# First-matrix blocks quantised during attention, and a reordered layernorm, in a transformer layer on eight cores

### What is the reference?

```python
# attention: 16 heads, 2048 tokens, width 1024, latent width 256
scores = jnp.clip(jnp.einsum('bhqd,bhkd->bhqk', Q, K), -80.0, 80.0)
scores = jnp.where(causal, scores, -jnp.inf)
weights = jax.nn.softmax(scores / jnp.sqrt(jnp.float32(d_qk)), axis=-1)
attn = jnp.einsum('bhqk,bhkd->bhqd', weights, V)...
x = _layernorm(x + attn @ W_O)

def fake_quant_weight(w, bits=8):
    scale = jnp.max(jnp.abs(w)) / qmax
    return jnp.clip(jnp.round(w / scale), -qmax - 1, qmax) * scale

def qat_lora_linear(x, W, b, A, B):
    return x @ fake_quant_weight(W).T + b + 2 * (x @ A.T) @ B.T

h = gelu(qat_lora_linear(x, W_fc, ...))      # W_fc is 4096 x 1024
x = _layernorm(x + qat_lora_linear(h, W_proj, ...))   # W_proj is 1024 x 4096
```

### What does the change do?

The two scales are made apart: that of the first matrix at unit 140, that of the second where both were. Fourteen blocks of the first matrix (blocks 8 to 21) are fetched from head pairs 4 and 5 on through three buffers, and DVE rounds one at every eighth unit from 160 on and makes it integers three units later. The integers go into memory that holds the values of head pairs that are done, for which the values are now laid out by head pair. The other blocks follow as before, fewer of them during the output projection. The mean's square of the layernorm is taken by ACT straight from PSUM in place of two DVE passes, and the statistics come one step later. After the output projection the last token block's layernorm comes ahead of most of the quantisation. The last two units of each query block are divided differently, PSUM banks of the first feed-forward product are reordered, and in its first tile four low-rank matmuls are issued together, one to each quarter of the rows.

```diff
             units.append((qb, [kt]))
-        units += [(qb, [4 * qb + 3, 4 * qb + 1]), (qb, [4 * qb + 2])]
+        units += [(qb, [4 * qb + 1]), (qb, [4 * qb + 3, 4 * qb + 2])]
     return units
...
     (diagonal(g % NU) > 0) + (width(g % NU) > diagonal(g % NU)) for g in range(NG)))
-SCALE_AT = NG - 26
+SCALE_AT = (140, NG - 26)
...
                 items.append(("next", c + 1, NEXT_AT.index(u)))
-            if NU * c + u == SCALE_AT + 8:
-                items.append(("scale", 0, 0))
+            for m in range(2):
+                if NU * c + u == SCALE_AT[m] + 8:
+                    items.append(("scale", m, 0))
     return items
...
     RSC = [at("RSC%d" % i, [128, 512], F32, 159744 + 2048 * i) for i in range(2)]
+    YW = [at("YW%d" % i, [128, 1024], F32, 155648 + 4096 * i) for i in range(2)]
     UPt = at("UPt", [128, TC], BF16, 172032)
...
     DB = [PSB[5], BIG[:, 512:1024]]
-    UPB = [BK[0], BK[2], BK[3], BK[1], BK[4]]
+    UPB = [BK[0], BK[2], BK[4], BK[3], BK[1]]
     DNB = [BK[4], BK[5], BK[1]]
...
     s_y = sem("s_y")
-    d_qw = [sem("d_qw%d" % i) for i in range(15)]
+    d_qw = [sem("d_qw%d" % i) for i in range(21)]
     s_q1 = sem("s_q1")
...
+    EARLY, EARLY_AT = 14, 160
+    BLOCKS = list(range(8, 22)) + list(range(8)) + list(range(22, 32))
     def piece(k):
         if k < 32:
-            return wFCr[128 * k:128 * k + 128, :], RTF[:, 1024 * k:1024 * k + 1024], 0
+            b = BLOCKS[k]
+            return wFCr[128 * b:128 * b + 128, :], RTF[:, 1024 * b:1024 * b + 1024], 0
         r = (k - 32) % 4
...
                 RTP[(k - 32) // 4][:, 1024 * r:1024 * r + 1024], 3)
-    BUF = [k % 7 for k in range(32)] + [7, 8, 9, 10, 0, 1, 2, 3, 11, 12, 13, 14] + \
-        [k % 4 for k in range(44, NK)]
+    BUF = [4 + k % 3 for k in range(EARLY)] + [k % 7 for k in range(EARLY, 32)] + \
+        [0, 1, 2, 3, 0, 1, 9, 10, 2, 3, 11, 12, 13, 14, 15, 16, 17, 18, 19, 20] + \
+        [k % 4 for k in range(52, NK)]
     USE = [BUF[:k + 1].count(BUF[k]) for k in range(NK)]
-    ON_SCALAR = range(7, 38)
+    RESIDUAL = {9: 16, 11: 24, 15: 32}
+    ON_SCALAR = range(21, 36)
+    ROUND_AT = [3, 4, 5, 6, 7, 8, 9, 11, 12, 13, 14, 19, 20, 21, 22]
     def slot_of(k):
...
             return QX[b - 4][:, :]
-        return XR[1 + (b - 7) // 4][:, 1024 * ((b - 7) % 4):1024 * ((b - 7) % 4) + 1024]
+        if b > 18:
+            return YW[b - 19][:, :]
+        return XR[(1 + (b - 7) // 4) % 3][:, 1024 * ((b - 7) % 4):1024 * ((b - 7) % 4) + 1024]
     def landed(e, k):
...
     def quant_upto(dc):
-        return min(NK, 56 + 3 * dc)
+        return min(NK, 52 + 3 * dc)
...
         else:
-            e.wait_ge(s_sml, 1)
+            e.wait_ge(s_sml, a + 1)
     def heads2(t, a, b):
...
         rotary(1)
+        def maximum(m):
+            e.wait_ge(s_mxr, m + 1)
+            e.dma_start(MXT[0:1, 128 * m:128 * m + 128], MXR[:, m:m + 1]).then_inc(d_mx, 16)
+        def fetch(k):
+            if USE[k] > 1:
+                e.wait_ge(s_q2, k - BUF[:k][::-1].index(BUF[k]))
+            if BUF[k] in RESIDUAL:
+                e.wait_ge(s_xt, RESIDUAL[BUF[k]])
+            e.dma_start(slot_of(k), piece(k)[0]).then_inc(d_qw[BUF[k]], 16)
         for c in range(1, NPAIR - 1):
...
             rotary(c + 1)
-        e.wait_ge(s_mxr, 2)
-        e.dma_start(MXT[0:1, 0:256], MXR[:, 0:2]).then_inc(d_mx, 16)
+            if c == 3:
+                maximum(0)
+            if c in (4, 5):
+                for k in ((0, 1, 2, 3, 4), (5, 6, 7, 8, 9))[c - 4]:
+                    fetch(k)
+        for k in range(10, EARLY):
+            fetch(k)
+        maximum(1)
         e.wait_ge(s_ax, 64)
-        for k in range(NK):
-            if USE[k] > 1:
-                e.wait_ge(s_q2, k - BUF[:k][::-1].index(BUF[k]))
-            if BUF[k] in (7, 11):
-                e.wait_ge(s_xt, 16 if BUF[k] == 7 else 24)
-            e.dma_start(slot_of(k), piece(k)[0]).then_inc(d_qw[BUF[k]], 16)
+        for k in range(EARLY, NK):
+            fetch(k)
         for n in range(8 * NTC):
...
             e.wait_ge(s_clip, CLIPS[g])
+            kts = TILES[u][1]
             for kt, qlo, ext, at in parts(u):
...
                 for i in range(2):
-                    o = D * kt + 64 * (2 * c + i)
+                    o = 2048 * c + 128 * kt + 64 * i
                     e.matmul(OB[n % 2][64 * i:64 * i + 64, lq:lq + ext], VP[:, o:o + 64],
                              PTB[g % NPT][:, 512 * i + at:512 * i + at + ext],
-                             start=first, stop=last)
+                             start=first, stop=last and kt == kts[-1])
             for kt, qlo, ext, at in parts(u):
...
                                   PTB[g % NPT][:, 512 * i + at:512 * i + at + ext],
-                                  start=first, stop=last)
+                                  start=first, stop=last and kt == kts[-1])
             mm.then_inc(s_pv, 1)
...
             else:
-                e.wait_ge(s_mx1, 16)
-                e.matmul(PSD[j % 2][:, 0:6], ONERF[0:1, :], MX1[0:1, 32:38], start=True,
-                         stop=True).then_inc(s_smm, 1)
+                e.wait_ge(s_mx1, 8 * a + 8)
+                e.matmul(PSD[j % 2][:, 0:3], ONERF[0:1, :], MX1[0:1, 32 + 3 * a:35 + 3 * a],
+                         start=True, stop=True).then_inc(s_smm, 1)
         for g in range(NG - LAG, NG):
...
         def adapt(nb):
...
                 e.wait_ge(d_ad, 16 * 4)
-                e.wait_ge(s_l1, 6)
+                e.wait_ge(s_l1, 3)
             e.wait_ge(s_xt, 8 * nb + 8)
...
         def up(t, oc):
...
             if t == 0:
-                e.wait_ge(s_q2, oc + 1)
+                e.wait_ge(s_q2, BLOCKS.index(oc) + 1)
             if oc == 0:
...
                     e.wait_ge(s_y, 32)
-            if t and oc in (3, 4):
-                e.wait_ge(s_pa, 8 * t - 5 + oc)
-            elif oc == 4:
+            if t and oc == 2:
+                e.wait_ge(s_pa, 8 * t - 1)
+            elif oc == 2:
                 e.wait_ge(s_sub, 24)
...
             if t:
-                lhs, rhs = BSF[:, 128 * q:128 * q + 128], UZ[r][:, o:o + TC]
-            else:
-                rows = slice(32 * r, 32 * r + 16)
-                lhs, rhs = BSF[rows, 128 * q:128 * q + 128], UO[rows, o:o + TC]
-            e.matmul(UPB[oc % 5][:, 0:TC], lhs, rhs, start=False, stop=True).then_inc(s_fc, 1)
+                e.matmul(UPB[oc % 5][:, 0:TC], BSF[:, 128 * q:128 * q + 128], UZ[r][:, o:o + TC],
+                         start=False, stop=True).then_inc(s_fc, 1)
+            elif r == 3:
+                for j in range(4):
+                    rows = slice(32 * j, 32 * j + 32)
+                    e.matmul(UPB[(oc - 3 + j) % 5][:, 0:TC], BSF[rows, 128 * q:128 * q + 128],
+                             UO[rows, 0:TC], start=False, stop=True).then_inc(s_fc, 1)
         def down(t, dc):
...
             for f in range(32):
-                if dc == 0 and f >= 30:
+                if dc == 0 and f >= 28:
                     e.wait_ge(s_gelu, 32 * t + f + 1)
...
                     totals(t - 1)
-            e.wait_ge(s_gelu, 32 * t + 30)
+            e.wait_ge(s_gelu, 32 * t + 28)
             down(t, 0)
...
             e.activation(RD[n % 2][:, :], RD[n % 2][:, :], AF.Exp, scale=-1.0).then_inc(s_rd, 1)
+        def mean_square(nb):
+            e.wait_ge(s_st1, 8 * nb + 8)
+            if nb >= 2:
+                e.wait_ge(s_xt, 8 * nb - 8)
+            e.activation(RSC[nb % 2][:, :], BK[4 + 2 * (nb % 2)][:, 0:512],
+                         AF.Square).then_inc(s_l1c, 1)
         def deviation(nb):
             rsc = RSC[nb % 2]
-            e.wait_ge(s_l1, 2 * nb + 2)
+            e.wait_ge(s_l1, nb + 1)
             e.activation(rsc[:, :], rsc[:, :], AF.Ln).then_inc(s_l1n, 1)
...
             elif kind == "v":
-                o = D * (4 * nb + m // 2) + 512 * (m % 2)
-                e.copy(VP[:, o:o + 512], bank[:, 0:512]).then_inc(s_eva, 1)
+                e.copy(VP[:, :].rearrange("p (c k x) -> p c k x", c=8, k=16)[
+                    :, 4 * (m % 2):4 * (m % 2) + 4, 4 * nb + m // 2, :],
+                    bank[:, 0:512].rearrange("p (c x) -> p c x", c=4)).then_inc(s_eva, 1)
             elif kind == "pq":
...
             nb, ds = s // 8, s % 8
-            if s in (10, 18, 26):
-                deviation((s - 10) // 8)
             y = XR[nb % 3][:, 512 * ds:512 * ds + 512]
...
             e.activation(YQ[s % 2][:, :], y, AF.Square).then_inc(s_sq1, 1)
-            if s >= 3:
-                round_piece(s + 4)
+            if s in (9, 17, 25):
+                mean_square((s - 9) // 8)
+            if s in (10, 18, 26):
+                deviation((s - 10) // 8)
+            if s in ROUND_AT:
+                round_piece(ON_SCALAR[ROUND_AT.index(s)])
+        mean_square(3)
         deviation(3)
-        round_piece(36)
-        round_piece(37)
         def deviations(t):
...
         def integers(k):
             if k in ON_SCALAR:
```

(71 more changed lines are left out.)

### What did one profiled run look like?

The page is one execution under the profiler, slowest core; times in us unless marked ns, Lnnn a source line. Parts: engine busy times, 40 slices in busy tenths (PEclk is TensorE's granted clock), DMA queues, the critical chain, the costliest instruction groups (busy, mean ns, idle before and its releaser), DMA issues.

```text
span 1065.9 us, 23346 instructions; the slowest of 8 cores (1062.7 to 1065.9 us)
## 1 busy us (share of the span) xinstructions
PE 969.9 (91%) x8170; PEld 661.7 (62%) x8170; DVE 583.2 (55%) x1179; ACT 657.9 (62%) x954; POOL 60.1 (6%) x113
## 2 busy tenths in 40 slices
PE   4898888888898888998699899999999999999995
PEld 1343444444444444443257688888888888888884
DVE  4457787877888877779986502405042230603214
ACT  1346999999999999798753153444525444353541
POOL 4000111110111101100000000000000000000000
PEclk9998999999999999999999899999999999999998
DMA  9921333333454427887546200001000000100002
GB/s 134 173 90 40 109 121 112 118 121 109 134 148 127 139 80 229 232 275 234 178 158 217 101 1 15 28 2 41 2 26 16 11 31 2 36 6 26 17 11 70
DMA packets 35440, 99.05 MB, mean 93 GB/s; under 512 B 4544, under 2 KB 12992, under 8 KB 34944
## 3 DMA queue, kind: packets, MB, share of 16 engines
q0 software_dynamic: 15504, 52.96, 18.6%
q1 hardware_dynamic: 19824, 44.60, 13.0%
HBM read 97.54 MB, written 8.39 MB: 99 GB/s over the span
## 4 chain that ended last, share of the span: by engine, by line
PE 62%; DVE 12%; ACT 10%; issue 9%; DMA 6%; POOL 1%; DVEq 0%; ACTq 0%; SPq 0%; POOLq 0%
PE PSD L730 15%; PE PS L751 15%; PE PSD L568 8%; ACT PT L832 7%; PE PSD L751 5%; DMA WUK<-wUK 4%; PE PS L730 3%; DMA STG<-wPRr 2%; DVE QK L1058 2%; PE PSD L580 2%; PE PSD L738 2%; ACT RD L800 2%; PE BIG L599 2%; PE BIG L605 2%; DVE XA L1037 1%
## 5 line engine op out<-in xcount | busy, mean ns | idle before, releaser
L832 ACT ACTIVATE PT<-PSD 128x1024 bf16<-128x1024 f32 (+1 forms) x288 | 271.3, 979 | 21.9 <-PE PSD L568 20.0
L730 PE MATMUL PSD<-XA,RTF 128*128 128x256 bf16 x1664 | 211.6, 275 | 3.9 <-DVE UO L1043 2.3
L568 PE MATMUL PSD<-QK 96*64 96x512 bf16 (+7 forms) x1280 | 175.9, 356 | 33.4 <-ACT PT L832 18.8
L730 PEld LDWEIGHTS PSD<-XA,RTF 128*128 128x128 bf16 x1664 | 161.6, 98 | 26.8 <-issue 5.0
L751 PE MATMUL PS<-HH,RTP 128*128 128x256 bf16 x1536 | 177.1, 274 | 0.0
L886 ACT ACTIVATE HH<-PSD,BFCS,SML 128x256 bf16<-128x256 f32 x208 | 115.0, 564 | 80.5 <-PE PSD L738 80.0
L751 PEld LDWEIGHTS PS<-HH,RTP 128*128 128x128 bf16 x1536 | 150.4, 98 | 20.6 <-issue 1.7
L568 PEld LDWEIGHTS PSD<-QK 96*64 96x64 bf16 (+1 forms) x1280 | 63.4, 109 | 125.6 <-issue 115.0
L1076 DVE TENSOR_SCALAR PT<-PT 128x1024 bf16<-128x1024 bf16 (+3 forms) x288 | 108.2, 381 | 42.0 <-ACT PT L832 39.7
L1180 DVE TENSOR_SCALAR UPt<-PSD,SML 128x256 bf16<-128x256 f32 x8 | 3.9, 484 | 201.1 <-PE PSD L772 201.1
L895 ACT ACTIVATE PTMP<-PS,BPRS,SML 128x256 f32<-128x256 f32 x48 | 26.9, 561 | 107.7 <-PE PS L756 107.7
(11 more groups left out here) (203 smaller groups left out, 1204.6 us busy)
## 6 DMA issues: line engine op xcount, KB each, us to landing
STG<-wFCr POOLq DMA_DIRECT2D x32, 512.0 KB, 3.8
STG<-wPRr POOLq DMA_DIRECT2D x32, 512.0 KB, 3.8
STG<-wPRr SPq DMA_DIRECT2D x24, 512.0 KB, 5.4
STG<-wFCr SPq DMA_DIRECT2D x20, 512.0 KB, 8.1
XR<-xP POOLq DMA_DIRECT2D x16, 512.0 KB, 8.6
out<-OST SPq DMA_DIRECT2D x56, 128.0 KB, 1.9
QX<-wFCr SPq DMA_DIRECT2D x12, 512.0 KB, 8.2
XR<-wPRr SPq DMA_DIRECT2D x8, 512.0 KB, 7.2
```

The costliest lines, as they stand in the source:

```text
L568: mm = e.matmul(PSD[slot][64 * hf:64 * hf + 64, 512 * i + at:512 * i + at + ext], KH[c % 2][i][0:rows, 128 * kt + 64 * hf:128 * kt + 64 * ...
L730: e.matmul(UPB[oc % 5][:, 0:TC], RTF[:, 1024 * oc + 128 * i:1024 * oc + 128 * i + 128], xa(i, TC * t, TC), start=(i == 0), stop=False)
L832: e.activation(heads2(PTB[a % NPT], 0, ext), heads2(PSD[j % 2], 0, ext), AF.Exp, scale=ISQ).then_inc(s_exp, 1)
```

### How fast was the old version?

| | before |
|---|---|
| three runs, us | 1067.71, 1137.54, 1067.75; median 1067.75 |
| profiled execution, us | 1067.47 (span 1065.9; other cores 1062.7 and up) |
| busy over the span | PE 969.9 us (91%), PEld 661.7, DVE 583.2 (55%), ACT 657.9 (62%), POOL 60.1 |
| chain that ended last, by engine | PE 62%, DVE 12%, ACT 10%, issue 9%, DMA 6% |
| mean granted TensorE clock | 0.985 |
| DMA | 99.05 MB, mean 93 GB/s |

### Did it help?

Faster: a run takes 1.4% less time than it did.

The changed kernel takes 1052.77 us in the median (1050.67 to 1054.15) against 1067.73 us before. The ratio is 0.9858, with a 95% interval from 0.9838 to 0.9879: 15 us less, 1.4%. The profiled execution took 1054.15 us (span 1052.6 on core 0, 1047.9 to 1052.6 on all).

A forecast was written before the change was run, and what follows sets the result against it. The prediction took DVE to bound the output projection and ACT to bound attention. Its terms, 10 + 3 - 5 = 8 us gained, gave 1059 us, with a range of 1048 to 1069 us.

The forecast's parts named there:

- 10 from the projection: Output projection: of 13 us of DVE passes taken out, 10 us gained, as PE's 2.2 us per step then bind.
- 3 from the start of the feed-forward part: Start of feed-forward: low clock costs about 3 us of 10; busier projection and four low-rank matmuls together return 3 us.
- 5 lost in attention: Attention, units 160 to 267: 20 us more DVE work, about 96% busy; waits behind key copies lose 5 us.
- 9 us of integer passes: Output projection, steps 8 to 31: 13 integer passes leave DVE, 9 us.
- 4 us of statistics: Output projection: six DVE passes of the mean's square go, 4 us.
- Ten key copies with 0.5 us of waiting each: Attention: ten copies of the next pair's keys stand in DVE's order, a 0.5 us wait behind each, 5 us lost.
- The feared case: Attention: DVE sets the pace, key copies stall PE and ACT 1.5 to 2 us; about 20 lost against 13 gained, 1075 us.
- Later stages, forecast 0: Later stages: claimed to stay as they are.

### Why the time fell by 15 us, and where the forecast was off

The forecast was 1059 us, a gain of 8 as the sum of 10 from the projection, 3 from the start of the feed-forward part and 5 lost in attention. Measured were 1052.8 us and a gain of 15. The direction and the range held, but the forecast had half of the gain. Two of its three terms were mis-sized: the gain at the start was 6.2 us too small and the loss in attention 4.0 us too large. A fourth, a loss of 2.7 us in the later stages, was missing and took part of these two back.

**Main cause.** Two parts carry the gain, nearly equally. Without the blocks quantised during attention the changed kernel takes 0.9913 of the time before in place of 0.9858, 5.9 us more. Without the grouping of the low-rank matmuls it takes 0.9911, 5.7 us more. Together that is 11.6 of 15.2 us (1.4% on the chip of the experiments). No experiment isolates the other 3.6 us; the stages below say where they lie.

**Projection, forecast -10, measured -9.7 us.** The size was right, partly by luck. The forecast took DVE alone as the bound, added 9 us of integer passes that leave the stage and 4 us of statistics, and counted 10 of the 13. With no block quantised early the stage took 87.0 us in place of 78.4, so the early blocks bring 8.6 us. With the statistics' two passes back on DVE it took 78.7, so that term is 0.3 us in place of 4. Another 0.8 us lies in the rest of the change. DVE was not the bound alone. A step's quantising is a chain: ACT rounds, then DVE converts. In that stage DVE waited for ACT's rounding for 9.4 us before the change, for 10.9 us with no block quantised early and for 6.4 us in the changed kernel. Blocks that leave the stage shorten both engines' part; that passes taken from DVE alone turn into such waiting is how the two traces are read here, and no run separated the two engines' shares.

**Start of the feed-forward part, forecast -3, measured -9.2 us.** This is the term that was furthest off. The forecast saw the low clock and named the grouping, and put 3 us on both. It overlooked that in the kernel before each of the 32 small matmuls of 16 rows left the weight loads idle for 0.21 us; a block took 1.19 us where it now takes 0.96, while in the later tiles, where the same matmul has 128 rows, nothing stands idle. Putting the single matmuls back into the changed kernel lengthens the stage from 33.4 to 39.5 us. So the grouping brings 6.1 us there; a wait of 1.1 us of PE for the first GELU, which comes with the grouping, is already taken off. The Trainium skill (page "TensorEngine Tiling (Array Packing)", section "Key Properties") says that a change of the array's tiling mode drains the engine; the trace agrees, with 0.21 us of idle weight loads ahead of the small matmul and none ahead of the one with 128 rows. The other 3.1 us are in the trace, not in an experiment: PE waited 1.7 us for the first GELU before, and does not in the changed kernel with single matmuls; and the mean granted clock of the first 10 us was about 0.69 before and 0.83 with single matmuls on five of eight cores (1.00 on three), which makes 1.4 us. In the 5 us ahead of the stage PE had been busy for 1.1 us before the change and for 2.3 us after it. The two rounding passes that left ACT explain little of this: put back, they cost 0.8 us.

**Attention, forecast +5, measured +1.0 us.** Ten key copies with 0.5 us of waiting each were forecast, and the changed kernel shows such waits: from 280 to 440 us PE waits 5.5 us in eleven for the copy of the next pair's keys. But they are mostly not new: in the same stretch the kernel before has 2.9 us of them, and the changed kernel with no block quantised early 3.7. The forecast took a whole wait for the increase of it. By that last run the early blocks cost attention 1.9 us; the rest of the change took 0.9 us off it, which no run divides further. The feared case, DVE setting the pace, is real but further on: with two more integer passes for each early block attention grew by 14 us, the key copies made PE wait 14.8 us in ten, and the kernel took 0.998 of the time before. How much of this is DVE's added time, its coming as three passes in a row, and the lower clock of that stretch was not separated.

**Later stages, forecast 0, measured +2.7 us.** The forecast said that they stay as they are. The changed kernel quantises four blocks of the second matrix fewer ahead of the first residual add; DVE idles for 9 us ahead of the adapter's scaling and does those blocks between the adds, for which PE waits. With the old order, and nothing else changed, the stretch went back to 478.0 us (477.5 to 479.5 on the eight cores, against 479.4 to 482.5; the five other kernels with the changed order had 479.6 to 480.0 in the median) and the kernel to 0.9836 of the time before, 2.4 us less than the changed kernel's ratio gives. The intervals of the two ratios overlap (0.9819 to 0.9852 and 0.9838 to 0.9879), so that the kernel as a whole got faster is not shown; that the stretch did is. By the traces PE does not wait longer for the adds in total (4.4 us against 4.1), but three times in place of once, and more of its matmuls behind these waits ran at the lower clock, 3.2 us lost against 2.0.

The grouping's worth depends on the rest: alone in the kernel before it saved 5.4 us in its stage and 2.4 us at the end. DVE's last quantising passes came no earlier (598 us in both traces), and PE waited 8.4 us for residual adds in place of 4.8. In the changed kernel 5.7 us of 6.1 reached the end.

### What carries over to other kernels?

Look in the trace for a small matmul with few rows that stands between full ones, and for the idle time of the weight loads on its two sides; issue such matmuls together, one to each quarter of the rows, or look whether the same matmul with its rows filled up stands somewhere without that idle time. Work moved into a stage bound by another engine can be nearly free and then cost most of its length: here the first 20 us cost 1.9, the next 19 cost 14. Before a wait that you read is booked as a loss, look how much of it is there already; and before an engine's order is changed, look where it will stand idle while work is ready for it.

### What did the runs show of the hardware?

A matmul of 16 rows between matmuls of 128 rows left weight loads idle for 0.21 us each time, 32 times in a stage, 6.9 us in all (core 4 with single matmuls; 6.7 to 7.2 on the eight cores). Four matmuls of 32 rows on four row groups cost that once, 1.7 us for the stage, and started within 0.01 us of each other. With the rows filled up to 128 it did not occur in 224 matmuls. The page "TensorE: Matmul & The Clock Gate" of the Trainium skill, section "Part 3: Packing small matmuls — row/col tiling", gives about 4 ns between such starts; the trace agrees within its 10 ns steps.

The same stage of the same kernel came in two lengths, 1.5 us apart: 31.9 us on a core whose granted clock stayed 1.00 (core 2, after) and about 33.4 us on cores with 0.83 to 0.86 over its first 10 us; with single matmuls 38.2 us on three cores with 1.00 and 39.5 us on five with 0.83 or 0.84. How busy PE was ahead of the stage doesn't tell the two apart: 2.3 of the last 5 us on core 2 and on core 0 alike.
